# Second layer norm, scores and first routing moved into the chunk loop; split weights kept in DRAM; another tile order in the second feed-forward

## The diff under test

In each step of the chunk loop, three steps behind (LN2 = 3), the two tiles whose residual is finished are normalised, transposed, split and scored; the scores come as raw sums and the sigmoid is taken for eight tiles at once. The first half is ranked in step 7 and placed in step 8. The split weights of the first feed-forward are written to DRAM during it, eight stores from ScalarE's queue, and read back into dead buffers during the chunk loop. The second feed-forward runs 6 shared, 46 expert and 10 shared tiles; its shared tiles are transposed and split there, like those of the experts, since the split rows of the loop are not kept. Its second half is ranked, weighed and placed in three different jobs. In the first feed-forward the splits of two pairs of experts and of the down weights move into its first jobs, and their low parts from GpSimd to VectorE. The rows of x are loaded by two queues in turn.

```diff
-FRONT = 12
-JOBS = ([("sh", n) for n in range(FRONT)] + [("ex", x) for x in range(NX)]
-        + [("sh", n) for n in range(FRONT, NT)])
+FRONT = (12, 6)
+JOBS = [SH[:FRONT[f]] + EX + SH[FRONT[f]:] for f in range(2)]
+LATE = 3
+LN2 = 3
...
+    t1 = weights(1, [Q0, Q0 + W13B, Q0 + 2 * W13B, G0], [BR + i * SL for i in range(4)])
+    kept = {name: [nc.dram_tensor(f"kept_{name}{k}", [HH if name[1] == "2" else P, NE, D if name[1] == "2" else UP],
+                                  F32, kind="Internal").ap() for k in range(2)]
+            for name in ("w13h", "w13l", "w2h", "w2l")}
...
# SyncE
+        def bring_back():
+            t = ffn[1]
+            ups = [("w13h", 0), ("w13h", 1), ("w13l", 0)]
+            sp.wait_ge(s["ot_ok"], NG * UPS[0])
+            sp.dma_start(t["w13h"][0][:, :, :].bitcast(F32), kept["w13h"][0]).then_inc(s["back13"], 16)
+            sp.wait_ge(s["on_ok"], UPS[3])
+            sp.dma_start(t["w13l"][1][:, :, :].bitcast(F32), kept["w13l"][1]).then_inc(s["back13"], 16)
+            sp.wait_ge(s["o_ok"], DOWNS)
+            for name in ("w2h", "w2l"):
+                for k in range(2):
+                    sp.dma_start(t[name][k][:, :, :].bitcast(F32), kept[name][k]).then_inc(s["back2"], 16)
+            for i in (1, 2):
+                name, k = ups[i]
+                sp.wait_ge(s["ot_ok"], NG * UPS[i])
+                sp.dma_start(t[name][k][:, :, :].bitcast(F32), kept[name][k]).then_inc(s["back13"], 16)
...
-        load_x(sp, 0)
+        load_x(sp, 0, 0)
...
+        load_x(sp, 1, 0)
...
-        load_up(1, E, NE, "rw_sh")
-        for p in range(PAIRS):
-            load_up(1, 2 * p, 2 * p + 2, f"rw_p{p}")
-
-        sp.wait_ge(s["o_ok"], NC)
-        load_shared_down(1, "rw_sd")
-        load_down(1)
+        bring_back()
...
# TensorE, feed-forward: shared tiles of the second one are transposed too
+                if q == 0 and f == 1:
+                    pe.wait_ge(s["back13"], 16 * 4)
+                    pe.wait_ge(s["posi_ok"], NG + 1)
...
-                if q + 2 < NJ and JOBS[q + 2][0] == "ex":
+                if q + 2 in TURNED[f]:
                     turn_in(q + 2)
...
# TensorE, chunk loop
+            def turn_rows(c):
+                pe.wait_ge(s["l2_xn"], NG * (c + 1))
+                if c + LN2 >= NC:
+                    pe.wait_ge(s["dlt_ok"], NC)
+                for g in range(NG):
+                    for k in range(KD):
+                        mm = pe.transpose(ps[:, 2, (k * NG + g) * P:(k * NG + g + 1) * P],
+                                          xn2[:, c * NG + g, k * P:(k + 1) * P], ident[:, C_ID:C_ID + P])
+                mm.then_inc(s["l2_t"], 1)
+
+            def scores(c):
+                pe.wait_ge(s["l2_lo"], c + 1)
+                if c > 0:
+                    pe.wait_ge(s["l2_sc"], c)
+                for k in range(KD):
+                    mm = acc3(pe, ps[0:E, 3, 0:NG * P], gh[:, k, :], gl[:, k, :], xhi2[:, k, :], xlo2[:, k, :],
+                              k == 0, k == KD - 1)
+                mm.then_inc(s["l2_s"], 1)
+
+            def turn_scores(c):
+                pe.wait_ge(s["l2_sT"], c + 1)
+                for g in range(NG):
+                    mm = pe.transpose(ps[:, 3, g * E:(g + 1) * E], sT2[0:E, g * P:(g + 1) * P],
+                                      ident[0:E, C_ID:C_ID + E])
+                mm.then_inc(s["l2_st"], 1)
+
-            for c in range(NC + 2):
+            for c in range(NC + LN2 + 1):
                 if 0 < c < NC:
                     predict(c)
                 if 0 < c <= NC:
                     within(c - 1)
-                if c >= 2:
+                if 2 <= c < NC + 2:
                     turn(c - 2)
+                if c > LN2:
+                    turn_scores(c - LN2 - 1)
                 if c < NC:
                     deltas(c)
...
                 if c < NC - 1:
                     update(c)
-                if c >= 2:
+                if LN2 <= c < NC + LN2:
+                    turn_rows(c - LN2)
+                if c == NC:
+                    positions(1, 0)
+                if 2 <= c < NC + 2:
                     project_out(c - 2)
                 if 0 < c < NC:
                     across(c, 1)
+                if LN2 <= c < NC + LN2:
+                    scores(c - LN2)
...
-        front(1)
         feed_forward(1)
...
# ScalarE, first feed-forward
+                if f == 0 and q in (0, 1):
+                    high_pair(q + 2)
+                if f == 0 and q in (2, 3):
+                    high_down(q - 2)
+                for i, (name, k) in enumerate(itertools.product(("w13h", "w13l", "w2h", "w2l"), range(2))):
+                    if f == 0 and q == FIRST[0][0] + 8 + 3 * i:
+                        keep(name, k)
...
# ScalarE, after the chunk loop
-        high_shared_up(1)
-        for p in range(PAIRS):
-            high_pair(1, p)
-        act.wait_ge(s["wo_ev"], NT)
-        high_shared_down(1)
-        high_down(1)
-        layernorm(2, 0)
-        sigmoid(1, 0)
-        layernorm(2, 1)
-        sigmoid(1, 1)
         feed_forward(1)
...
# GpSimd, before the first dispatch
-        low_shared(0)
-        for p in range(PAIRS):
-            low_pair(0, p)
-        low_down(0)
+        low_shared()
+        for p in range(PAIRS - LATE + 1):
+            low_pair(p)
...
# VectorE, both feed-forwards
+                if q == 3:
+                    place_rows(f, 1)
                 if q < NJ:
                     product(q)
...
+                if q == 1:
+                    rank_experts(f, 1)
                 if q == 2:
-                    route(f, 1)
+                    weigh_experts(f, 1)
+                if f == 0 and q in (4, 5):
+                    low_pair(PAIRS - LATE + q - 3)
+                if f == 0 and q in (6, 7):
+                    low_down(q - 6)
...
+                for n in range(NC, NT):
+                    if f == 1 and q == LAST[1][1] + 7 + n - NC:
+                        combine(n)
...
# VectorE, chunk loop
+            def scale_rows(c):
+                ns = slice(c * NG, (c + 1) * NG)
+                v.wait_ge(s["l2_dev"], c + 1)
+                link(v.reciprocal(rstd[:, ns], stdev[:, ns]))
+                v.scalar_tensor_tensor(out=offset[:, ns], in0=moments[:, ns, 0], scalar=-1.0, in1=rstd[:, ns],
+                                       op0=ALU.mult, op1=ALU.mult).then_inc(s["l2_off"], 1)
...
-            for c in range(NC + 2):
+            for c in range(NC + LN2 + 1):
                 if c < NC:
                     residues(c)
-                if c >= 3:
-                    statistics(c - 3)
-                if c >= 2:
+                if c > LN2:
+                    raw_scores(c - LN2 - 1)
+                if LN2 <= c < NC + LN2:
+                    scale_rows(c - LN2)
+                if 2 <= c < NC + 2:
                     low(c - 2)
...
                 if 0 < c <= NC:
                     normalize(c - 1)
-                if c >= 2:
+                if LN2 <= c < NC + LN2:
+                    low_rows(c - LN2)
+                if c == NC:
+                    place_rows(1, 0)
+                if 2 <= c < NC + 2:
                     residual(c - 2)
+                    statistics(c - 2)
+                if c == NC - 1:
+                    rank_experts(1, 0)
+                    weigh_experts(1, 0)
```

More of the change, by code:

```diff
@@ L56, with of_kind, turned @@
 ZW = GX * D // 4
-FRONT = 12
-JOBS = ([("sh", n) for n in range(FRONT)] + [("ex", x) for x in range(NX)]
-        + [("sh", n) for n in range(FRONT, NT)])
[L63 to L66, removed]
+SH = [("sh", n) for n in range(NT)]
+EX = [("ex", x) for x in range(NX)]
+FRONT = (12, 6)
+JOBS = [SH[:FRONT[f]] + EX + SH[FRONT[f]:] for f in range(2)]
+NJ = NX + NT
+TURNED = [[q for q in range(NJ) if f == 1 or JOBS[f][q][0] == "ex"] for f in range(2)]
+EXJ = [[q for q in range(NJ) if JOBS[f][q][0] == "ex"] for f in range(2)]
+FIRST = [[EXJ[f][g * GX] for g in range(NG)] for f in range(2)]
+LAST = [[EXJ[f][g * GX + GX - 1] for g in range(NG)] for f in range(2)]
 POS1 = 4
 PAIRS = E // 2
[L69 to L75, removed]
+LATE = 3
+LN2 = 3
+def of_kind(f, kind, q):
+    return sum(k == kind for k, _ in JOBS[f][:q + 1])
+def turned(f, q):
+    return len(TURNED[0]) * f + TURNED[f].index(q)
 def used(total, ring, r):
@@ L83, in shared_at @@
 def shared_at(n):
-    return [i for kind, i in JOBS if kind == "sh"].index(n) + 1
+    return [i for kind, i in JOBS[0] if kind == "sh"].index(n) + 1
 C_ID, C_TRI, C_STR, C_BLK = 0, P, 2 * P, 3 * P
@@ L180, in macaron @@
     upto = ident[:, C_UPTO:C_UPTO + E * E].rearrange("p (a b) -> p a b", a=E)
[L183 to L209, removed]
@@ new lines, in macaron, with weights @@
+    W13B = 4 * NE * UP
+    W2B = 4 * NE * D
+    def weights(f, up, down):
+        t = {"w13h": [], "w13l": [], "w2h": [], "w2l": []}
+        for i, (name, k) in enumerate(itertools.product(("w13h", "w13l"), range(KD))):
```

(173 more changed lines are left out.)

294 lines of the change are left out of this document (170 added, 124 removed).

## The computation

```python
x = x + 0.5 * ffn(layernorm(x))       # 8 experts, top 2, hidden size 176, and one shared expert
x = x + attn(layernorm(x))            # 6 heads, key 32, value 64
x = x + 0.5 * ffn(layernorm(x))       # the same weights as in the first line

def ffn(x):
    scores = sigmoid(x @ gate_w.T)
    top_scores, top_idx = top_k(scores, 2)
    combine = 2.5 * (top_scores / sum(top_scores)) spread over the 8 experts
    routed = sum over e of combine[:, e] * (silu(x @ w1[e]) * (x @ w3[e])) @ w2[e]
    shared = (silu(x @ sw1) * (x @ sw3)) @ sw2
    return routed + shared

def attn(x):
    q, k, v = short convolutions (4 taps, silu) of x @ Wq, x @ Wk, x @ Wv
    # gated delta rule along t: S = S * exp(g); S += k (v - k S) beta; o = q S
    return (rmsnorm(o) * silu(x @ Wg)) @ Wo
```

## Baseline

| what | value |
|---|---|
| time, median of 3 (lowest to highest) | 750.87 us (750.13 to 757.13) |
| the profiled execution: its own time, its span | 750.55 us, 748.7 us |
| mean granted TensorE clock over the span | 0.835 |
| busy PE / PEld / DVE / ACT / POOL | 489.9 / 441.8 / 487.4 / 285.8 / 273.8 us |
| chain that ended last, by engine | PE 52%, DVE 19%, POOL 10%, issue 7%, DMA 6%, ACT 4% |

### One profiled run, no edit

The page is one execution under the profiler, slowest core; times in us unless marked ns, Lnnn a source line. Parts: engine busy times, 40 slices in busy tenths (PEclk is TensorE's granted clock), DMA queues, the critical chain, the costliest instruction groups (busy, mean ns, idle before and its releaser), DMA issues.

```text
span 748.7 us, 18387 instructions
## 1 busy us (share of the span) xinstructions
PE 489.9 (65%) x6998; PEld 441.8 (59%) x6998; DVE 487.4 (65%) x948; ACT 285.8 (38%) x678; POOL 273.8 (37%) x249
## 2 busy tenths in 40 slices
PE   0625999999606999455000367777716699999970
PEld 0325999999505898245000267766613599999970
DVE  2797544467555658999797057667788755445643
ACT  2741355555225789521000012112446225555530
POOL 1298720151461000795598400000070573006225
PEclk9956999999855999688555589999856789999995
DMA  9962444364220000004200960000400144436544
GB/s 243 320 242 78 151 154 126 123 197 135 79 63 1 1 0 1 0 3 78 93 0 21 152 173 5 4 4 5 90 0 0 64 143 153 123 118 199 153 123 140
DMA packets 80924, 70.40 MB, mean 94 GB/s; under 512 B 33897, under 2 KB 75337, under 8 KB 80585
## 3 DMA queue, kind: packets, MB, share of 16 engines
q1 hardware_dynamic: 72120, 49.90, 24.2%
q0 software_dynamic: 6144, 16.79, 7.2%
q10 hardware_dynamic: 2576, 2.55, 1.3%
HBM read 37.49 MB, written 31.72 MB: 92 GB/s over the span
## 4 chain that ended last, share of the span: by engine, by line
PE 52%; DVE 19%; POOL 10%; issue 7%; DMA 6%; ACT 4%; SPq 1%; DVEq 0%; POOLq 0%; ACTq 0%
PE ps L338 12%; PE ps L339 11%; PE ps L340 11%; PE ps L587 3%; POOL yg L1160 3%; POOL U L1245 3%; POOL tmpP L1239 3%; PE ps L552 3%; PE ps L504 2%; PE ps L773 2%; PE ps L785 2%; DMA xin<-sorted_x 2%; DVE ysum L1475 2%; DMA yg<-sorted_y,posi 2%; PE ps L753 1%
## 5 line engine op out<-in xcount | busy, mean ns | idle before, releaser
L1160 POOL DMA_INDIRECT yg<-sorted_y,posi x64 | 61.0, 953 | 170.4 <-DMA sorted_y<-ysb 91.3
L1411 DVE TENSOR_TENSOR a<-sil,ps 128x176 f32<-128x176 f32 x124 | 41.6, 337 | 110.8 <-ACT sil L901 110.7
L338 PE MATMUL ps<-w2h,al 88*128 (+1 forms) x248 | 81.2, 328 | 0.0
L1147 POOL DMA_INDIRECT sorted_x<-xn,posi x64 | 63.4, 990 | 46.9 <-DVE posi L1397 27.8
L901 ACT ACTIVATE sil<-ps 128x176 f32<-128x176 f32 x124 | 39.4, 318 | 107.7 <-PE ps L340 107.7
L339 PE MATMUL ps<-w2l,ah 88*128 (+1 forms) x248 | 70.7, 285 | 0.0
L340 PE MATMUL ps<-w2h,ah 88*128 (+1 forms) x248 | 70.5, 284 | 0.0
L504 PE MATMUL ps<-ident,xn 128*128 128x128 f32 x96 | 22.0, 402 | 66.3 <-DVE xn L1321 65.5
L773 PE MATMUL ps<-R,tt 32*32 32x64 f32 x768 | 15.6, 227 | 73.1 <-DVE R L1623 68.5
L338 PE MATMUL ps<-w13h,xl 128*128 x184 | 59.8, 325 | 2.4 <-issue 2.4
L587 PE MATMUL ps<-ident,a 128*88 128x128 f32 x248 | 48.7, 279 | 19.2 <-DVE a L1411 19.2
(11 more groups left out here) (214 smaller groups left out, 1505.5 us busy)
## 6 DMA issues: line engine op xcount, KB each, us to landing
xin<-sorted_x SPq DMA_DIRECT2D x92, 128.0 KB, 2.3
sorted_y<-ysb SPq DMA_DIRECT2D x92, 128.0 KB, 1.7
sorted_x<-zero SPq DMA_DIRECT2D x8, 736.0 KB, 13.8
r<-in_L_ffn_w_dram SPq DMA_DIRECT2D x32, 176.0 KB, 4.6
r<-in_L_ffn_w_dram SPq DMA_DIRECT2D x4, 704.0 KB
X<-tri_out SPq DMA_DIRECT2D x1, 1536.0 KB, 6.5
inv_in<-U SPq DMA_DIRECT2D x1, 1536.0 KB, 5.1
tt<-inv_in SPq DMA_DIRECT2D x4, 288.0 KB, 7.1
```

The costliest lines, as they stand in the source:

```text
L338: pe.matmul(dst, ll, rh, start=start, stop=False, **kw)
L1147: pool.indirect_dma_start(sorted_x[g][:, :], bass.IndirectOffsetOnAxis(ap=ffn[f]["posi"][:, g, n * TOP + k:n * TOP + k + 1], axis=0), xn[: ...
L1160: pool.indirect_dma_start(t["yg"][:, slot % GR, :], None, sorted_y[g][:, :], bass.IndirectOffsetOnAxis(ap=ffn[f]["posi"][:, g, n * TOP + k ...
L1411: v.tensor_tensor(t["a"][:, q % 2, :], t["sil"][:, q % 2, :], ps[:, q % 2, HID:UP], ALU.mult).then_inc(s["a_ok"], 1)
```

## Measured

The changed kernel takes 761.6 us (median of 11 runs, 755.35 to 774.7) against 752.62 us for the kernel before (11 runs, 748.98 to 757.13). The ratio is 1.01, with a 95% interval of 1.007 to 1.013: about 1% slower, where 720 us had been forecast. The profiled execution of the changed kernel took 756.58 us (span 754.8), near the lowest.

What follows compares the result with a forecast made beforehand. Around the change the kernel was taken as bound by order, not one engine, and the second feed-forward by TensorE. Terms: -15 - 10 - 10 + 5 + 2 - 3 = -31, so 720 us, with 702 to 741.

Steps and rivals of the forecast that it cites:

- the 9.7 MB of stores: Stores of the split weights during the first feed-forward: forecast to cost about 2 us.
- The work put into the loop: Chunk loop: about 2 us more in each of five iterations, about 9 us of VectorE routing at its end: 19 us.
- the 43 us between the loop and the second feed-forward: Gap after the chunk loop, taken as 47 us: some 13 remain for the last tile's norm and scores.
- From the first product of the second feed-forward to its last expert eviction: Second feed-forward: six shared tiles fewer ahead of the experts save 13 us, transposing the six that stay costs 3; gain 10.
- the front: Start of kernel: half of the splits gone from GpSimd and x loaded by two queues take 10 us off.
- the splits that moved into the first jobs: First feed-forward: the splits that VectorE now does inside it cost 5 us.
- the tail: After the last expert eviction: lasts 29 us with 16 gathers, combining and store; begins 13 us sooner, less 3 for transposing.
- the clock: Whole kernel: a steadier clock gives 3 us.
- the loop with the gap behind it: Chunk loop and stage after it: 34 us saved less 19 us of added work, a gain of 15 us.
- its way to be wrong: Loop pays 5 us more in each of eight iterations, stores delay expert tiles 15 us: about 765 us; chance of slower 0.05.

## Looking back

### Why the prediction was wrong

**The main cause: the weights' way through DRAM.** The change keeps the split weights in DRAM: it stores them during the first feed-forward and reads them back during the chunk loop. The forecast of 720 us gave the 9.7 MB of stores 2 us and the read-backs nothing at all, with no price for what they do to other transfers. This is the step that failed. Measured, the stretch of expert tiles in which the stores run grew from 97.8 to 125.1 us. With six of the eight stores left out it fell to 111.4 us, and with all of them in place, but cut into 24 pieces spread over the jobs, to 102.4 us: that kernel takes 735.05 us, 2.6% less than the kernel before, where the change as made is 1% slower. So the way the stores are dealt out decides the sign. The packets of a store of 1.6 MB run for 4.4 to 4.9 us, those of one of 0.8 MB for 5.7 to 6.7; a tile's load that is issued beside it lands after 5.5 to 8.5 us instead of 2.3, and the order of the work asks for the tile about two jobs, some 4.3 us, after the load is issued. The mean share of busy DMA engines in that stage before the change, 0.47, does not show this. One store held up TensorE's load of expert numbers into registers instead, for 6.8 us in place of 2.2.

**The read-backs stop the instructions.** With the read-backs moved behind the loop, the loop took 136.5 us instead of 153.3, and TensorE's gaps of 4.0, 6.2 and 2.8 us in it were gone (none over 1.74). The packets that bring TensorE's instructions start 5.3 to 9.1 us apart beside the read-backs, and 3.3 to 4.4 us apart when these come after the loop. Each of the three long gaps ended 1.3 to 1.6 us after a late packet had landed. The Trainium skill, page "Runtime: NRT & Kernel Launch", section "Instruction fetch mechanics", says that instructions come in blocks of 16 KiB on a DMA queue that the sequencer drives. The trace agrees, with its 60 packets of 16,384 bytes; what drives the queue, no run here shows. The same section of the Trainium skill calls the cost of crossing such a block mostly hidden; here it is not, with gaps of about 1 us (up to 2.8) in the loop before the change and of 6.2 us beside a bulk read.

**The work put into the loop** was forecast at 19 us: 2 us more in each of five iterations, and 9 us of routing at the end. With the read-backs out of the way it cost 13.6 us. The iterations that take a tile along cost little: in that run the loop took 93.7 us from its start to the last new state S (the seventh of its eight steps), against 94.6 before. Within this, from the first state to the third, where no tile is taken along yet, it was 2.2 us shorter (25.0 instead of 27.2), for a reason that stays open, and from the third to the seventh, where the tiles are, it took 59.3 us instead of 57.9. The rest, 14.5 us, comes after. The timeline of the changed kernel shows VectorE ranking and weighing the first half in step 7, and placing its rows in step 8 (steps counted from 0; first and last instruction of each):

```profile
562.90 0.69 DVE L1495 TENSOR_TENSOR gt<-sc 128x512 f32<-128x512 f32 x1 [1.52 <-ACT sc L970]
...
568.19 0.18 DVE L1520 SCALAR_TENSOR_TENSOR c<-s,rden 128x16 f32<-128x16 f32 x1
...
574.85 0.21 DVE L1531 TENSOR_TENSOR full<-ps,ident 128x64 f32<-128x64 f32 x1
...
577.81 0.18 DVE L1546 TENSOR_SCALAR owner<-owned 128x23 int32<-128x23 f32 x1
```

That is 5.5 and 3.1 us, with 1.5 us of waiting for the sigmoid ahead of them: about 10 us, near the 9 forecast. This is read from the trace; no run took the routing out.

**Right:** of the 43 us between the loop and the second feed-forward 12.4 remain (forecast: 13 of 47, with the loop's end taken 4.6 us earlier). From the first product of the second feed-forward to its last expert eviction 8.9 us were gained, forecast 10. VectorE's first routing no longer crawls beside GpSimd's splits (0.23 us for the step that ended 1.59 us after the one before it), and the front gained 15.6 us, forecast 10. Most of it is the routing: from its second comparison to the first product it took 22.6 us before and 9.5 after, so that 2.5 us are left for all that comes ahead of it, the loading of x by two queues among it; no run took the two apart. The stage with the splits that moved into the first jobs became 1.0 us longer in the profile of the changed kernel and 4.8 to 6.6 us in the five experiments, forecast 5.

**Wrong in small:** the tail was taken as unchanged and grew by 2.5 us, and the clock was to give 3 us. Over the span the mean granted clock was 0.831, against 0.835 before. It fell where TensorE had to wait: 0.89 in the expert tiles of the first feed-forward (1.00 before), and the same 716 matmuls were busy 106.48 us instead of 95.30. With the stores spread, where no wait in that stretch was over 1.1 us, it was 1.00 again. That a wait of several us also slows what follows was missing in the forecast.

**In sum:** 55.2 us were gained in three stages (15.6, 30.7 and 8.9), and 61.3 us lost, 27.3 and 30.4 of them in the two stages in which the weights travel. Against the forecast's terms, the stores cost 25 us more than their 2, and the loop with the gap behind it gained 0.3 us instead of 15, for 16.8 us of read-backs that had no term. The forecast had named the right loser as its way to be wrong (a loop that pays, and stores that delay the tiles by 15 us), and gave it a chance of 5%.

### What to carry to other kernels

A bulk transfer that has nobody waiting for it still has neighbours. Ask what else uses the DMA engines while it runs, how long it fills them at a stretch, and how much slack the neighbours' loads have between issue and use; cut it into pieces shorter than that slack and spread them. Loads of registers and instructions are such neighbours too: in a loop of many small instructions a bulk read can stop the engine.

### What the runs showed of the hardware

The length of the rows did not matter for the hold-up: with rows of 1,408 bytes instead of 12,672 the expert stretch took 126.7 us instead of 125.1. The Trainium skill, page "DMA: Bandwidth & Descriptors", section "Queues, rings and completion order", says that each DMA engine takes turns between the queues by whole packets, typically of about 9 to 17 descriptors. Whether that is so, and how large a turn is, no run here shows; this run shows only that the hold-up did not shrink with the rows.

TensorE's load of 23 expert numbers into registers happens four times in a kernel. In the seven traces it took 6.5 to 6.8 us four times, in the changed kernel and in three of the experiments, and each time the packets of a 0.8 MB store ran beside it almost from its start to its end. The other 24 loads, none of them beside a store, took 2.2 to 2.9 us. By which path a store holds up such a load stays open.
